# Three of ten TensorE-gathered edge columns moved to Pool's indirect gathers in a graph network kernel

### What does this kernel compute?

```python
def _nnconv(x, src, dst, edge_attr, ew, eb, rw, rb):
    W = (edge_attr @ ew + eb).reshape(edge_attr.shape[0], x.shape[1], rw.shape[1])
    msg = jnp.einsum('ei,eio->eo', x[src], W)
    return jax.ops.segment_sum(msg, dst, num_segments=x.shape[0]) + x @ rw + rb
...
for i in range(N_LAYERS - 1):
    h = relu(batchnorm(_nnconv(h, src, dst, edge_attr, ...)))
h = relu(_nnconv(h, src, dst, edge_attr, ...)) @ pred_w + pred_b
...
h = jax.ops.segment_max(inputs[src] * timestamp, dst, num_segments=inputs.shape[0]) @ W.T + b
```

### Which lines change?

TensorE's columns per chunk (`TP`) go from 10 to 7, and Pool's (`TG`) from 16 to 19. The weight product of the picked columns is made in lots of five and two instead of five and five; the second lot's transpose still takes 80 rows, the last 48 of them zeros. The transpose of the first lot stands after two steps instead of three. As 14 isn't a multiple of the four PSUM banks, the bank goes by the column within the chunk, and the wait for a bank counts back to the pick that last read it. The tiles of keys, one-hots and masks shrink with `TP`.

```diff
-TP = 10
-TH = TP // 2
+TP = 7
+TH = 5
+HALVES = ((0, TH), (TH, TP))
 TG = T - TP
...
-        xe = slots(sb, "xe", [P, TP * D])
+        xe = slots(sb, "xe", [P, 2 * TH * D])
...
+            def since_bank(j):
+
+                if j >= BANKS:
+                    return BANKS
+                return TP + j - max(k for k in range(TP) if k % BANKS == j)
+
             def pe_step(e, c, j):
                 i, s = c
-                g = s * TP + j
-                bank = g % BANKS
-
-                gate(e, "pe", s_pick, i * (SLOTS * TP) + (b_pick + g - BANKS + 1))
+                bank = j % BANKS
+
+                gate(e, "pe", s_pick, number(c) * TP + (b_pick + j - since_bank(j) + 1))
...
-                for q, (k, m) in enumerate(PE_PIECES):
+                for q, (k, m) in enumerate(pieces_of(half)):
                     ins = e.matmul(pE[:, q, 0:m * ROW], xeT[:, :], edge_w[:, k * ROW:(k + m) * ROW],
                                    start=True, stop=True)
...
             def pe_body(e, c1, c2):
-                for j in range(HEAD, HEAD + 3):
+                for j in range(HEAD, HEAD + 2):
                     pe_step(e, c1, j)
                 pe_turn(e, c1, 0)
-                for j in range(HEAD + 3, TP - 1):
+                for j in range(HEAD + 2, TP - 1):
                     pe_step(e, c1, j)
                 pe_product(e, c1, 0)
                 pe_step(e, c1, TP - 1)
...
                 def next_picks(*js):
                     for j in js:
-                        if c1 is not None:
+                        if c1 is not None and j < TP:
                             pick(e, c1, j)
...
-        PE_PIECES = [(k, min(3, TH - k)) for k in range(0, TH, 3)]
+        def pieces_of(half):
+            m = HALVES[half][1] - HALVES[half][0]
+            return [(k, min(3, m - k)) for k in range(0, m, 3)]
```

More of the change, by code:

```diff
@@ L42 @@
 assert CHUNKS % SLOTS == 0 and CHUNKS <= P and ZONES * NEAR >= NB and TH * D <= P
-assert SLOTS * TP % BANKS == 0 and W0 * W1 * W2 == EPAD and STREAM % W2 == 0
+assert W0 * W1 * W2 == EPAD and STREAM % W2 == 0
 class Count:
@@ L236, in vector_start @@
                 e.sem_inc(s_free[s].sem, 1)
+                if TP < 2 * TH:
+                    e.memset(xe[s][:, TP * D:], 0.0)
                 e.memset(parts[s][:, NB:ZONES * NEAR, :].bitcast(F32), 0.0)
@@ L634, in pe_turn @@
                     return
-                gate(e, "pe", s_pick, number(c) * TP + ((half + 1) * TH + b_pick))
-                e.transpose(pT[0][0:TH * D, 0:P], xe[c[1]][:, half * TH * D:(half + 1) * TH * D], ident[:, :]
+                a, b = HALVES[half]
+                gate(e, "pe", s_pick, number(c) * TP + (b + b_pick))
+                e.transpose(pT[0][0:TH * D, 0:P], xe[c[1]][:, a * D:(a + TH) * D], ident[:, :]
                             ).then_inc(s_xt.sem, 1)
@@ L708, in act_rows @@
                 gate(e, "act", s_prod, number(c) * 2 + (half + 1 + b_prod))
-                for q, (k, m) in enumerate(PE_PIECES):
-                    ins = e.copy(G[s][:, TG + half * TH + k:TG + half * TH + k + m, :],
+                at = TG + HALVES[half][0]
+                for q, (k, m) in enumerate(pieces_of(half)):
+                    ins = e.copy(G[s][:, at + k:at + k + m, :],
                                  pE[:, q, 0:m * ROW].rearrange("p (t c) -> p t c", c=ROW))
@@ L738, in pick @@
                 i, s = c
-                g = s * TP + j
-                gate(e, "dve", s_gath, i * (SLOTS * TP) + (b_gath + g + 1))
-                e.tensor_reduce(xe[s][:, j * D:(j + 1) * D], pG[g % BANKS].rearrange("p (r d) -> p d r", d=D),
+                gate(e, "dve", s_gath, number(c) * TP + (b_gath + j + 1))
+                e.tensor_reduce(xe[s][:, j * D:(j + 1) * D], pG[j % BANKS].rearrange("p (r d) -> p d r", d=D),
                                 AX.X, ALU.max).then_inc(s_pick.sem, 1)
@@ L787, in body @@
                     gate(e, "dve", s_pick, n * TP + (TP + b_pick))
-                    m_p = mark(tt(e, msg[:, TG:T, :], xe[s][:, :].rearrange("p (t d) -> p t d", d=D),
+                    m_p = mark(tt(e, msg[:, TG:T, :], xe[s][:, 0:TP * D].rearrange("p (t d) -> p t d", d=D),
                                   by[:, TG:T, :], ALU.mult))
```

### What did one profiled run look like?

How to read it: one execution, slowest core, us unless ns; L and a number is a source line. 1 busy time by engine, 2 the same in 40 slices (tenths; PEclk the granted TensorE clock), 3 DMA queues, 4 the chain that set the end, 5 groups by cost and what they waited for, 6 DMA issues and landing times.

```text
span 16876.3 us, 173153 instructions
## 1 busy us (share of the span) xinstructions
PE 12403.5 (73%) x48794; PEld 8999.4 (53%) x48794; DVE 7229.3 (43%) x15692; ACT 6252.9 (37%) x6911; POOL 8100.0 (48%) x8528
## 2 busy tenths in 40 slices
PE   4777777777277777777747777777775777777775
PEld 2555555555155555555535555555553555555553
DVE  3444444444344444444434444444443333333332
ACT  1334333434133333433323334434442333333332
POOL 4444444444544444444444444444445455555555
PEclk7888888888688888888878888888887788888887
DMA  2222222222122222222212222222221111111110
GB/s 64 58 58 59 58 57 58 58 58 58 41 56 58 58 57 58 59 57 58 58 40 66 58 58 58 59 58 58 58 58 40 24 26 26 27 25 26 25 26 18
DMA packets 555882, 838.15 MB, mean 50 GB/s; under 512 B 192965, under 2 KB 381695, under 8 KB 555590
## 3 DMA queue, kind: packets, MB, share of 16 engines
q0 software_dynamic: 272768, 465.16, 11.4%
q1 hardware_dynamic: 283078, 372.58, 7.1%
HBM read 707.52 MB, written 129.56 MB: 50 GB/s over the span
## 4 chain that ended last, share of the span: by engine, by line
PE 43%; another core or an unknown queue 26%; issue 19%; ACT 4%; DVE 4%; DMA 1%; POOL 1%; ACTq 1%; DVEq 0%; SPq 0%; POOLq 0%
PE pY L627 32%; PE pY L629 6%; PE pY L649 4%; ACT hot_key L513 2%; DVE run L828 1%; ACT not_near L524 1%; DVE xe L741 1%; ACT apart L508 1%; DVE msg L804 1%; PE pT L637 1%; POOL gathered L461 1%; DVE gathered L222 1%; ACT xeT L699 0%; ACTq L190 0%
## 5 line engine op out<-in xcount | busy, mean ns | idle before, releaser
L627 PE MATMUL pY<-part,hot_key 128*128 128x400 f32 x39680 | 10145.2, 396 | 2119.6 <-issue 1806.4
L627 PEld LDWEIGHTS pY<-part,hot_key 128*128 128x128 f32 x39680 | 7916.9, 213 | 3328.3 <-issue 2805.9
L461 POOL DMA_INDIRECT gathered<-conv_table,idx x5952 | 5650.2, 949 | 6658.3 <-DVE idx L845 4695.0
L741 DVE TENSOR_REDUCE xe<-pY 128x16 f32<-128x400 f32 x4960 | 2757.5, 571 | 8824.3 <-remote 5041.0
L508 ACT ACTIVATE apart<-keys,zone_lane 128x1280 f16<-128x1280 f16 x1984 | 2595.9, 1358 | 2698.4 <-PE pY L629 2171.9
L710 ACT COPY gathered<-pY 128x432 f32<-128x432 f32 x1488 | 610.8, 462 | 6252.7 <-remote 5048.9
L461 POOL DMA_INDIRECT gathered<-max_table,idx x1984 | 1883.0, 949 | 1746.2 <-DVE idx L845 1097.3
L513 ACT ACTIVATE hot_key<-apart 128x1280 fp32r<-128x1280 f16 x1984 | 2401.4, 1260 | 0.0
L629 PE MATMUL pY<-near_mask,not_near 25*128 25x400 bf16 x4960 | 1812.4, 365 | 228.8 <-issue 228.5
L804 DVE TENSOR_REDUCE msg<-gathered 128x256 f32<-128x2304 f32 x744 | 1558.0, 2094 | 0.2
L828 DVE TENSOR_TENSOR_SCAN run<-same,run,msg 128x26 f32<-128x26 f32 x7936 | 1478.2, 260 | 0.6
(11 more groups left out here) (112 smaller groups left out, 940.0 us busy)
## 6 DMA issues: line engine op xcount, KB each, us to landing
keys<-key_rows SPq DMA_DIRECT2D x496, 320.0 KB
scanned<-run SPq DMA_DIRECT2D x496, 208.0 KB
gathered<-conv_table,idx POOLq DMA_INDIRECT x5952
attr<-in_attr SPq DMA_DIRECT2D x372, 104.0 KB
gathered<-max_table,idx POOLq DMA_INDIRECT x1984
nears<-near_rows SPq DMA_DIRECT2D x496, 62.5 KB
conv_table<-rows SPq DMA_DIRECT2D x42, 504.0 KB, 3.3
gathered<-scanned,idx POOLq DMA_INDIRECT x392
```

The lines of the kernel that those rows point to most:

```text
L461: e.indirect_dma_start(out=G[s][:, t, 0:width], out_offset=None, in_=table[:, :], in_offset=bass.IndirectOffsetOnAxis(ap=idx[s][:, t:t + 1 ...
L627: e.matmul(pG[bank], hot_key[s][:, z, j * P:(j + 1) * P], part[:, z * NEAR:(z + 1) * NEAR, :], start=(z == 0 and k == 0), stop=False)
L741: e.tensor_reduce(xe[s][:, j * D:(j + 1) * D], pG[g % BANKS].rearrange("p (r d) -> p d r", d=D), AX.X, ALU.max).then_inc(s_pick.sem, 1)
```

### How long did it take before?

| | before |
|---|---|
| time, median of 3 runs | 16864.23 us |
| the profiled execution's own time | 16878.18 us |
| its span | 16876.3 us |
| TensorE matmul busy | 12403.5 us (73%) |
| Pool busy | 8100.0 us (48%) |
| VectorE busy | 7229.3 us (43%) |
| ScalarE busy | 6252.9 us (37%) |
| mean granted TensorE clock | 0.817 of full speed |

### Did it help?

Change in run time: +0.7%.

The changed kernel takes 16987.09 us (median of 11 runs, 16855.54 to 17026.33) against 16863.01 us before (median of 12): ratio 1.007, 95% interval 1.0052 to 1.0087. It is slower, by 0.7% and not by the 5.5% that was forecast. Inside the kernel, though, much changed.

The account below looks back on a forecast made before the run. Pool's gather batch, not TensorE, was taken to bound the edge stages: 372 convolution cycles of 34.6 us, 124 maximum cycles of 30.2 us and 1183 us for the rest gave 17799 us; predicted 17800 us, range 16500 to 18900 us.

Parts of the forecast that it names:

- what bounds the edge stages: Edge stages, each chunk: VectorE's waiting picks finish only when Pool's gather batch runs out; cycles 32.55 us (convolution), 28.81 us (maximum).
- the price of the gathers: Pool's batch, each chunk: three more gathers add 3.8 us, all on the path; indices to release goes from 23.6 to 27.4 us.
- what three TensorE columns are worth: Each chunk: about 3.5 us per column off TensorE shortens only the tail, to 7.2 us (convolution) and 2.8 us (maximum).
- the other side: Edge stages: picks finish before the standstill, Pool issues without a break, 25.3 us a cycle, about 13700 us; faster given 0.28.
- The gathers' own length: Pool's gathers: without the waiting for indices, which alone is idle, one gather costs 1.28 us.

### Why the prediction missed

**The measured outcome.** A chunk's cycle is Pool's batch of indirect gathers, during which the signals between the other engines come late, and a pause of Pool in which they catch up. The change costs and saves nearly the same amount per chunk, on one path. Three more indirect gathers lengthen Pool's batch: put into the kernel before without anything else, they cost 1990 us (18853 against 16863 us). Three columns fewer for TensorE, with their picks and keys, shorten the pause in which the other engines catch up after a batch: alone they save 1863 us (15000 against 16863 us). The two add up to 127 us; measured are 124 us, 0.7%. With the 16884 us that the kernel before took beside these two runs the sum would be 86 us, so the agreement to 3 us is luck; that the two nearly cancel is not in doubt.

**Right: what bounds the edge stages.** The prediction held that TensorE's large busy share (73%) doesn't set the pace, and that a chunk's cycle runs from the indices that VectorE writes, through Pool's batch of gathers, to VectorE's picks of TensorE's columns, which stand still until the batch has run out (the release), and from there to the next indices (the tail). TensorE lost 3187 us of busy time and the time went up; and with each gather replaced by a fill of the same busy time on Pool (the gathered rows left out) the kernel took 11638 us, at 92% TensorE.

**Right: the price of the gathers.** It said 3.8 us per chunk, all on the path; added alone they made the cycle 4.0 us longer in the convolutions (32.6 to 36.6) and 3.9 us in the maximum stage. In the changed kernel the standstill of the maximum stage ends 27.9 us after the indices, against 27.4 predicted.

**Wrong: what three TensorE columns are worth.** This is the term that failed. The prediction let them shorten "only the tail", from the release to the next indices: 8.96 to 7.2 us in the convolutions and 5.21 to 2.8 us in the maximum stage, 1.8 and 2.4 us per chunk, about 950 us in all. Alone (with 16 gathers, the rows of three columns left out) they are worth 3.9 us (32.6 to 28.7) and 3.2 us (28.9 to 25.7), 1863 us. In the maximum stage of the changed kernel the release is where it was forecast and the size was off: the tail read there is 0.7 us, not 2.8. In the convolutions the mechanism was off as well as the size. The tail grew, to 12.1 us, because the first weight product and then the last column both come after the release. But in 63% of the cycles, short ones of 27.5 us in the mean, the release came earlier, in the middle of the batch: 16.5 us after the indices in the one read, where the kernel before has 23.59, and about 14 us in the median. Something gets through there in the kernel before too: its timeline has the pick below, 16.55 us after the indices (written at 2019.53), and only the three behind it waited until the release at 2043.12.

```profile
2036.08 0.57 DVE L741 TENSOR_REDUCE xe<-pY 128x16 f32<-128x400 f32 x1 [8.89 <-remote]
```

With ten columns that opening could not help, since picks were left over; with seven, in a short cycle, one pick is left when the standstill sets in, and the opening is enough for it. I had read the last wait and taken the one that ended in the middle for part of it.

**Half right: the other side.** The strongest counter-case was that with less TensorE work the picks get done in time and Pool goes on without a break, 25.3 us a cycle and 13700 us. Something near the first half happened in 63% of the convolution cycles, 27.5 us each: one pick was still held up, but let through in the middle of the batch. Going on without a break undid it: a batch that follows the last one within 1 us nearly always gets a long cycle, 42.2 us in the mean. A rest of about 2.3 us for Pool before each batch of the convolutions, work added and none taken away, took the changed kernel from 16987 to 15914 us, and the share of cycles over 34 us from 37% to 12%. So Pool's missing pause is a cause of the long cycles and not a mere companion; the long cycles that are left with the rest are unexplained.

**The gathers' own length.** The prediction's 1.28 us a gather makes 24.3 us of 19; added to the kernel before, without the rest of the change, they took 23.5 us. In the changed kernel's convolutions the batch took 24.9; gathers that VectorE's multiplies stretch (below) account for 1.3 of the 1.4 us more.

### What carries over to other kernels?

When work moves between two engines, find out on which path each of them lies, and test the two halves apart: a result near 1 can be two large effects, here of 11 to 12% each way. When an engine is idle "because of" another, list every wait that ends within the cycle, not only the last: an earlier, partial release decides what happens once there is less to wait for. And where one engine's activity holds up the others, a short rest for it can be worth more than the time that it takes, as the 2.3 us here were; look at the distribution of cycles, not only at their mean.

### What did the hardware show?

**In this kernel, long runs of indirect gathers slow the other engines down to a crawl.** TensorE, in the kernel before, within one column and with nothing in the program to wait for between its instructions (timeline, with Pool's last gather and the release of VectorE's picks; the last row is a column at full speed, for comparison):

```profile
2038.16 0.29 PEld L627 LDWEIGHTS pY<-part,hot_key 128*128 128x128 f32 x1 [1.27 <-issue]
2038.87 0.49 PE L627 MATMUL pY<-part,hot_key 128*128 128x400 f32 x1 [1.71 <-issue]
...
2039.29 0.95 POOL L461 DMA_INDIRECT gathered<-conv_table,idx  x1 [0.30 <-issue]
2039.57 0.29 PEld L627 LDWEIGHTS pY<-part,hot_key 128*128 128x128 f32 x1 [1.11 <-issue]
2040.28 0.83 PE L627 MATMUL pY<-part,hot_key 128*128 128x400 f32 x2 [0.92 <-issue]
...
2043.12 1.54 DVE L741 TENSOR_REDUCE xe<-pY 128x16 f32<-128x400 f32 x3 [6.46 <-remote]
...
2047.86 1.73 PE L627 MATMUL pY<-part,hot_key 128*128 128x400 f32 x8
```

One instruction starts every 0.70 us, while eight matmuls with their weight loads take 1.73 us at full speed. The batch also has semaphore waits that end some 9 us after the instruction that signals ("remote" in the profile, since the late signal matches no instruction's end): VectorE's pick at 2036.08 is that of a column that TensorE ended at 2027.13. Such late signals set in some 7.6 us after the indices in the kernel before (median); TensorE's own instructions slow down later, here from 2033.5 on, 14 us after them. All of it is over some 2 to 4 us after the last gather's end: 2.9 us in the kernel before (2039.29 + 0.95 to 2043.12), 3.5 in the long cycle of the changed kernel (2085.37 + 0.94 to 2089.85), 2.2 where Pool rested. The Trainium skill, Perfetto Trace Analysis, "DMA Instruction — SWDGE (GPSIMD)", states that a gather's profiled end is the end of its descriptors' generation and not of its transfer. This trace agrees: the last packet of the gathers' DMA queue ends at 2041.47, 1.2 us after the last gather (1.2 us in the median too). That leaves 1.7 us of the 2.9 to the release. That the indirect gathers are the cause is shown by the run with fills in their place, in which picks wait for TensorE alone and the kernel takes 11638 us. By which path they act, and whether the taking of a trace has a part in it, stays open and wasn't tried. After the standstill TensorE also starts at a lower granted clock: 0.70 in the mean from 2012 to 2020 in the kernel before, a mix of its two levels, 1.2 and 2.4 GHz, after a standstill like the one above, and 1.00, 2.4 GHz, from 2020 to 2027, after TensorE had been busy from 2012 on without a break; the mean over the whole execution is 0.817 before, 0.732 after and 0.959 with fills in place of the gathers.

**A VectorE multiply holds up a gather.** Timeline of the changed kernel:

```profile
2023.37 2.68 DVE L223 TENSOR_TENSOR gathered<-gathered,attr 128x2432 f32<-128x2432 f32 x1
2023.63 3.24 POOL L464 DMA_INDIRECT gathered<-conv_table,idx  x1 [0.30 <-issue]
```

The gather takes 3.24 us instead of 0.95 and ends 0.8 us after the multiply does (2026.87 and 2026.05). All 340 gathers of the changed kernel's convolutions that took over 1.2 us overlap such a multiply; of the 5952 of the kernel before none took that long. The Trainium skill, SBUF — State Buffer, "Who interferes with whom", states that a VectorE instruction with two inputs in SBUF contends with a GpSimd instruction that reads SBUF; this trace agrees. Before, Pool's pause covered the multiply; with fewer pauses the mean gather of the convolutions went from 949 to 1020 ns.
